# Three routing batches of 20, 8 and 4 tiles in a fused attention and expert kernel, in place of two of 20 and 12

## The chip, the cores and the metric

The kernel runs on one core of a Trainium2 chip. A core has a matrix engine (PE, with its weight loads shown as PEld), a vector engine (DVE), a scalar engine (ACT), a general engine (POOL, also called GpSimd) and a queue engine (SP) that starts DMA transfers. The metric is the time of one execution on the device, in microseconds (us). Each time below is a median of three runs unless it says that it belongs to the profiled execution.

## The reference

Four sequences of 1024 rows of 256 numbers (4096 rows, or 32 tiles of 128 rows) go through a cross-attention block and then through a layer of eight experts. Only the routing part matters here:

```
xt = layernorm(x).reshape(N, D)              # N = 4096, D = 256
scores = softmax(xt @ Wr, axis=-1)           # 8 experts
G, idx = top_k(scores.T, k)                  # k = 1024 rows for each expert
X_in = xt[idx]
h = gelu(X_in @ W1 + b1);  X_e = h @ W2 + b2
out[idx] += G * X_e;  out += x
```

## The kernel before

The attention block runs over eight blocks ("chunks") of 512 rows, that is four tiles each. The routing of the first five chunks (20 tiles) is begun inside the eighth chunk's loop. The tail behind the loop, written out by hand, finishes the last two blocks: block 6 is normalised by ACT, turned by PE (`ROUTE_TURNED`), and its router logits come in `ROUTED[0]`, which ACT copies to `logits` (L904). Block 7 is done in two halves `h` of two tiles: DVE adds the residual and takes statistics (L1739 to L1753), POOL makes the deviations `veps` and `rstd` (L2077, L2081), DVE normalises (`x2n`, L1761), PE turns (L1304), ACT and DVE copy to `x2T` (L910, L1769), PE makes the logits (L1275, `ROUTED[1]`), and DVE copies those to `logits` (L1771). That last copy raises `logits_ready` to the number for which every engine waits in `attention_over`.

Then comes the routing. `softmax(first, end)` works on a range of tiles: DVE takes the maximum over the experts (L1610) and subtracts it (L1612), ACT takes the exponential (`exponents`, L794), DVE sums (L1616), takes the reciprocal (L1619) and multiplies (L1621). The scores of four tiles are then copied sixteen times each so that 16 rows of a turned tile hold one expert (`copied(k)` from `replicated(k)`, 512 columns; `k` is the chunk). PE turns these copies (`turn_scores`, L1141), and `take_spread(k)` (L800 on ACT, L1628 on DVE) brings them from PSUM to `spread`, which ends as 128 x 4096.

The threshold of each expert is found in eight rounds. In each, DVE counts how many scores reach a candidate in one part of `spread` (L1797), ACT does the same in the rest with a sign function (L933), PE sums within each expert, and the next candidate follows. Round 0 uses candidates that are constants, so the first 20 tiles are counted early (`early_count`, L1645), and their count is handed to round 0's count as its start value `early`. `FIRST_SCAN` is the number of columns that DVE counts in round 0 and ACT takes what is left; `C_START` holds the constant that makes up for ACT's sign sums.

PE's clock is kept up by `keep_awake(n)`, which issues n matmuls of 128x512 whose result nobody reads (L1237). Semaphores named in the code set the order between engines, and each engine runs its own list in the order in which it is written.

Of the kernel before, what the change touches and what calls it, by code (L numbers as in the profile page):

```python
# [28 lines left out]
P = 128  # L29
# [28 lines left out]
FIRST_SCAN = 864  # L58
# [28 lines left out]
def constants():  # L87
# [32 lines left out]
    for i, act_share in enumerate((N - EARLY * P - FIRST_SCAN, N - SCAN, 0)):  # L120
        c[:, C_START + i] = act_share / 2 - CAP + N * (j == 0)
# [48 lines left out]
def build_kernel(nc, x_d, ctx_d, wq_d, wk_d, wv_d, bq_d, bk_d, bv_d, wr_d, w1_d, b1_d, w2_d, b2_d,  # L170
# [5 lines left out]
    with ctx:  # L176
# [22 lines left out]
        early = sb("early", [P, 1], f32)  # L199
# [480 lines left out]
        def _(act):  # L680
# [110 lines left out]
            def exponents(first, end):  # L791

                act.wait_ge(maxima_taken, 1 if first == 0 else 2)
# [49 lines left out]
            def chunk(b, g, parity, has):  # L843
                for slot in range(3 * NQUAD):
# [33 lines left out]
                    if has["spread"]:  # L878
                        if slot == 2:
                            tally.wait(q_stacked, 16 * 12 * NCH)  # L880
                            exponents(0, EARLY)
# [18 lines left out]
            for d in range(KD):  # L900
# [5 lines left out]
                           ACT.Copy).then_inc(logits_ready, 1)  # L906
            for h, d in ((0, 0), (0, 1), (1, 0)):
# [5 lines left out]
            attention_over(act)  # L913
            exponents(EARLY, NT)
            act.wait_ge(scores_ready, 2)
            act.activation(copied(5), replicated(5), ACT.Copy).then_inc(copies_ready, 1)
            take_spread(5)
            take_spread(7)
            for r in range(ROUNDS - 1):

                first = EARLY * P + FIRST_SCAN if r == 0 else SCAN
# [67 lines left out]
        def _(pe):  # L989
# [324 lines left out]
            keep_awake(12, ROUTE_TURNED[0])  # L1314
# [3 lines left out]
            turn_scores(5, NCH)  # L1318
# [120 lines left out]
        def _(dve):  # L1439
# [165 lines left out]
            def softmax(first, end):  # L1605

                n = end - first
                batch = 1 if first == 0 else 2
                shape = [P, NE, n]
# [4 lines left out]
                   .then_inc(maxima_taken, 1)  # L1614
                dve.wait_ge(exps_ready, batch)
# [15 lines left out]
            def early_scores():  # L1631
# [3 lines left out]
                softmax(0, EARLY)  # L1635
# [6 lines left out]
            def early_count():  # L1642
# [4 lines left out]
                                       ALU.is_ge, ALU.add, accum_out=early[:, 0:1]))  # L1647

# [106 lines left out]
            for h in range(2):  # L1755
# [8 lines left out]
                if h == 1:  # L1764
                    dve.wait_ge(last_x2n, 2)
                    dve.memset(idle[:, :], 0.0).then_inc(x2n_ready, 1)
            dve.wait_ge(last_turned, 3 * KD)
# [10 lines left out]
            softmax(EARLY, NT)  # L1778
            dve.wait_ge(scores_ready, 2)
            dve.tensor_copy(copied(6), replicated(6)).then_inc(copies_ready, 1)  # L1780
            take_spread(6)
            for r in range(ROUNDS):
                if r == 0:
                    dve.wait_ge(spread_ready, NCH)
                    cand, first, end = cf[:, C_CAND:C_CAND + 1], EARLY * P, EARLY * P + FIRST_SCAN
                    start = early[:, 0:1]
# [218 lines left out]
        def _(pool):  # L2005
# [77 lines left out]


# [8 lines left out]
            pool.wait_ge(scores_ready, 2)  # L2093
            pool.tensor_copy(copied(7), replicated(7)).then_inc(copies_ready, 1)
# [107 lines left out]
```

## Time and profile before

| what | value |
|---|---|
| median of 3 runs | 759.44 us (758.99 to 759.69) |
| the profiled execution, its own time | 757.73 us |
| its span, from first to last instruction | 755.9 us |
| PE busy | 700.7 us, 93% |
| DVE busy | 598.2 us, 79% |
| POOL busy | 412.5 us, 55% |
| ACT busy | 394.4 us, 52% |
| mean granted PE clock | 0.973 |

Times in the views are microseconds from the start of the span. The attention part with its tail ends at about 316 us, the routing lasts until about 357 us, when the first gather of rows is asked for, and the eight experts fill what is left. The profiled execution lies 1.7 us under the median of the runs; 1.8 us of its own time are outside its span.

### The profile page before, as it was taken

The numbers are of one execution on the slowest core, as the hardware profiler recorded it, in microseconds if no ns is written. First come the engines' busy times: TensorE is split into PE (matmuls) and PEld (weight loads), VectorE is DVE, ScalarE is ACT, GpSimd is POOL, SyncE is SP. The second block draws the span as 40 slices with busy tenths as digits, with TensorE's granted clock in tenths as the row PEclk, the third lists the DMA queues.
The fourth block names the chain that finished last, engine by engine and source line by source line (L and its number), as shares of the span: only waits on it lengthen the run. The fifth ranks groups of instructions, "written<-read, shape, count | busy, mean of one in ns | idle before, by whom it ended". The sixth has DMA issues, their size and how long they took to land.

```text
span 755.9 us, 13074 instructions
## 1 busy us (share of the span) xinstructions
PE 700.7 (93%) x4045; PEld 476.0 (63%) x4049; DVE 598.2 (79%) x1297; ACT 394.4 (52%) x783; POOL 412.5 (55%) x433
## 2 busy tenths in 40 slices
PE   8799999999999999813999999999999999999996
PEld 4444444544554534502678788787887878878885
DVE  6876878977887886688897978969789698895762
ACT  4556677776768676361271552715527245263440
POOL 1355576666757583411528378284682855827225
PEclk9999999999999999965999999999999999999999
DMA  9554472737354460400325145251451614515114
GB/s 240 139 147 118 108 203 71 196 85 215 83 136 110 126 222 4 143 1 0 112 78 132 23 127 103 75 134 21 125 104 52 155 22 119 104 42 117 24 11 46
DMA packets 58714, 76.93 MB, mean 102 GB/s; under 512 B 7185, under 2 KB 46097, under 8 KB 58641
## 3 DMA queue, kind: packets, MB, share of 16 engines
q1 hardware_dynamic: 45904, 58.85, 27.9%
q0 software_dynamic: 12288, 16.79, 12.9%
q10 hardware_dynamic: 480, 0.79, 0.5%
q8 instruction: 21, 0.34, 0.2%
q14 instruction: 21, 0.16, 0.1%
HBM read 38.12 MB, written 16.78 MB: 73 GB/s over the span
## 4 chain that ended last, share of the span: by engine, by line
PE 81%; DVE 10%; issue 3%; DMA 2%; POOL 2%; ACT 2%; SPq 1%; DVEq 0%; POOLq 0%; ACTq 0%
PE bank L1397 24%; PE bank L1415 16%; PE bank L1420 8%; PE bank L1073 5%; PE bank L1054 5%; PE bank L1091 4%; PE bank L1087 3%; PE bank L1038 3%; PE bank L1096 3%; DVE copies L1797 2%; PE bank L1376 2%; DVE maxes L1530 2%; PE bank L1025 1%; PE bank L1111 1%; DVE bn L1457 1%
## 5 line engine op out<-in xcount | busy, mean ns | idle before, releaser
L1397 PE MATMUL bank<-xt,w1s 128*128 128x512 f32 x768 | 187.3, 398 | 0.0
L2035 POOL TENSOR_TENSOR sq<-ex 128x512 f32<-128x512 f32 x128 | 138.8, 1101 | 84.2 <-ACT ex L751 83.8
L1415 PE MATMUL bank<-w2s,hid 128*128 128x512 f32 x512 | 183.9, 402 | 0.0
L1397 PEld LDWEIGHTS bank<-xt,w1s 128*128 128x128 f32 x768 | 142.2, 188 | 31.2
L1420 PE MATMUL bank<-w2s,hid 128*128 128x256 f32 x512 | 133.3, 281 | 0.0
L966 ACT ACTIVATE hact<-bank,b1c 128x512 f32<-128x512 f32 x128 | 88.4, 690 | 84.9 <-PE bank L1397 83.4
L2145 POOL DMA_INDIRECT out_dram<-y,tok_now x64 | 115.9, 1812 | 14.6 <-issue 10.9
L1530 DVE TENSOR_REDUCE maxes<-bank 128x3 f32<-128x462 f32 (+1 forms) x192 | 101.2, 577 | 18.3 <-PE bank L1054 18.1
L2125 POOL TENSOR_TENSOR carrier<-carrier 128x1 f32<-128x1 f32 x72 | 34.4, 477 | 140.4 <-DVE tok_next L1919 100.4
L1415 PEld LDWEIGHTS bank<-w2s,hid 128*128 128x128 f32 x512 | 94.3, 188 | 17.9
L1420 PEld LDWEIGHTS bank<-w2s,hid 128*128 128x128 f32 x512 | 96.8, 189 | 4.6
L1953 DVE TENSOR_TENSOR hid<-hact,hid 128x512 fp32r<-128x512 f32 x128 | 88.4, 690 | 2.2
L751 ACT ACTIVATE ex<-bank 128x512 f32<-128x512 f32 x128 | 73.2, 593 | 30.1 <-PE bank L1073 29.6
L956 ACT ACTIVATE xt<-bank 128x512 fp32r<-128x512 f32 x32 | 19.0, 599 | 133.1 <-PE bank L1376 133.1
L1967 DVE SCALAR_TENSOR_TENSOR y<-bank,gate_now,y 128x256 f32<-128x256 f32 x64 | 31.0, 484 | 63.2 <-PE bank L1415 63.2
L2135 POOL DMA_INDIRECT xg<-x2n_rows,tok_next x64 | 66.3, 1035 | 19.1 <-issue 18.8
L1949 DVE CAST hid<-hact 128x512 fp32r<-128x512 f32 x128 | 72.2, 564 | 4.8 <-ACT hact L966 3.7
L1073 PE MATMUL bank<-qs,ks 128*128 128x512 f32 x192 | 73.4, 427 | 0.8 <-DMA qs<-qhi 0.8
L1054 PE MATMUL bank<-kbd,qhi 128*128 128x462 f32 (+1 forms) x192 | 69.6, 403 | 4.2 <-DVE maxes L1530 3.1
L1054 PEld LDWEIGHTS bank<-kbd,qhi 128*128 128x128 f32 x192 | 34.3, 191 | 48.2 <-DVE maxes L1530 40.8
L751 ACT ACTIVATE ex<-bank,cf 128x512 f32<-128x512 f32 x64 | 43.7, 683 | 26.8 <-PE bank L1073 26.8
L1073 PEld LDWEIGHTS bank<-qs,ks 128*128 128x128 f32 x192 | 32.9, 188 | 39.1 <-ACT ex L751 20.6
(210 smaller groups left out, 1014.2 us busy)
## 6 DMA issues: line engine op xcount, KB each, us to landing
w1raw<-w_dram SPq DMA_DIRECT2D x8, 1024.0 KB, 5.3
w2raw<-w_dram SPq DMA_DIRECT2D x8, 1024.0 KB, 5.4
qs<-qhi SPq DMA_DIRECT2D x60, 128.0 KB, 3.4
ks<-kst SPq DMA_DIRECT2D x96, 48.0 KB, 2.0
xc<-x_dram SPq DMA_DIRECT2D x8, 512.0 KB, 3.9
xr<-x_dram SPq DMA_DIRECT2D x8, 512.0 KB, 4.7
out_dram<-x SPq DMA_DIRECT2D x8, 512.0 KB, 5.0
x2n_rows<-x2n SPq DMA_DIRECT2D x8, 512.0 KB, 3.6
```

Of the source, the lines that this page charges most:

```text
L751: act.activation(ex[:, (quad % 2) * 6 + n, :], SCB[n % 2][:, :], ACT.Exp, scale=scale)\
L966: act.activation(hact[:, k % 4, :], HIDB[k % 4][:, :], ACT.Gelu, bias=b1c[:, k % MT:k % MT + 1]).then_inc(gelu_done, 1)
L1054: pe.matmul(banks[k % len(banks)][:, 0:n * L2], qhi[:, et, t * P:(t + 1) * P], kbd[:, et, j:j + n, :].rearrange("p j n -> p (j n)"), start ...
L1073: pe.matmul(SCB[n % 2][:, :], ks[:, pair, part * P:(part + 1) * P], qs[parity][:, pair, :], start=True, stop=True).then_inc(score_full, 1)
L1397: last = pe.matmul(HIDB[k % 4][:, :], w1s[a][:, at:at + P], xt[b][:, d, h * CT:(h + 1) * CT], start=(i == 0 and d == 0), stop=(i == 2 and ...
L1415: last = pe.matmul(YB[n % 2][:, :].rearrange("p (a d) -> p a d", a=2), hid[0][:, m, n * P:(n + 1) * P], w2s[:, :, m * D:(m + 1) * D], star ...
L1420: pe.matmul(YB[n % 2][:, 0:D], hid[1][:, m, n * P:(n + 1) * P], w2s[:, 0, m * D:(m + 1) * D], start=False, stop=False)
L1530: dve.tensor_reduce(maxes[:, t, et * HPT + j:et * HPT + j + n], banks[k % len(banks)][:, 0:n * L2] .rearrange("p (j n) -> p j n", n=L2), A ...
L1949: step(dve.tensor_copy(hid[0][:, m, cols], hact[:, k % 4, :]))
L1953: dve.tensor_tensor(hid[1][:, m, cols], hact[:, k % 4, :], hid[0][:, m, cols].bitcast(f32), ALU.subtract)\
L2035: pool.tensor_tensor(sq[:, (quad % 2) * 4 + 2 * i + part, :], e, e, ALU.mult)\
L2145: pool.indirect_dma_start(out_d[:, :], bass.IndirectOffsetOnAxis(tok_now[:, n:n + 1], axis=0), y[:, n, :], None, compute_op=ALU.add)\
```

## The change

The late routing of 12 tiles is split in two batches: tiles 20 to 27 (chunks 5 and 6) and tiles 28 to 31 (chunk 7). The logits of chunk 6, the last that the batch of 8 tiles needs, come from `ROUTED[0]`. On DVE, the maximum and the subtraction of the 8 tiles stand between the two halves of block 7's normalisation, and the rest of their softmax stands behind the second half. Their copies go to ACT and POOL ahead of `attention_over`, and PE turns them right behind block 7's logits, ahead of `keep_awake`, which gets 5 matmuls in place of 12. After `attention_over` only four tiles go through the softmax; DVE makes their copy, ACT takes all three turned chunks to `spread`, and a new `second_count` on DVE counts the 8 tiles with `early` as its start value. Round 0 has 512 columns left, of which DVE counts 288 and ACT 224 (before: 1536, as 864 and 672).

```diff
-FIRST_SCAN = 864
+ROUTED_FIRST = 28
+FIRST_SCAN = 288
@@ ScalarE
             act.activation(logits[:, (NCH - 2) * TPC:(NCH - 1) * TPC, :], ...
+            exponents(EARLY, ROUTED_FIRST, 2)
             for h, d in ((0, 0), (0, 1), (1, 0)):
...
-            attention_over(act)
-            exponents(EARLY, NT)
             act.wait_ge(scores_ready, 2)
             act.activation(copied(5), replicated(5), ACT.Copy).then_inc(copies_ready, 1)
-            take_spread(5)
-            take_spread(7)
+            attention_over(act)
+            exponents(ROUTED_FIRST, NT, 3)
+            for k in range(5, NCH):
+                take_spread(k)
@@ TensorE
             last.then_inc(routed, 1)
-            keep_awake(12, ROUTE_TURNED[0])
+            turn_scores(5, ROUTED_FIRST // TPC)
+            keep_awake(5, ROUTE_TURNED[0])
             attention_over(pe)
-            turn_scores(5, NCH)
+            turn_scores(ROUTED_FIRST // TPC, NCH)
@@ VectorE
+            def second_count():
+
+                dve.wait_ge(spread_ready, ROUTED_FIRST // TPC)
+                step(dve.tensor_scalar(above[:, 12 * 2 * P:16 * 2 * P], spread[:, EARLY * P:ROUTED_FIRST * P],
+                                       cf[:, C_CAND:C_CAND + 1], early[:, 0:1],
+                                       ALU.is_ge, ALU.add, accum_out=early[:, 1:2]))
+                settle()
@@ VectorE, the two halves of block 7
-                if h == 1:
+                if h == 0:
+                    dve.wait_ge(logits_ready, NCH - 1 + PRIMED["logits_ready"])
+                    best_taken(EARLY, ROUTED_FIRST)
+                else:
                     dve.wait_ge(last_x2n, 2)
                     dve.memset(idle[:, :], 0.0).then_inc(x2n_ready, 1)
+                    softmax(EARLY, ROUTED_FIRST, 2)
@@ VectorE, behind attention_over
-            softmax(EARLY, NT)
-            dve.wait_ge(scores_ready, 2)
-            dve.tensor_copy(copied(6), replicated(6)).then_inc(copies_ready, 1)
-            take_spread(6)
+            best_taken(ROUTED_FIRST, NT)
+            softmax(ROUTED_FIRST, NT, 3)
+            dve.wait_ge(scores_ready, 3)
+            dve.wait_ge(copies_ready, 7)
+            dve.tensor_copy(copied(7), replicated(7)).then_inc(copies_ready, 1)
+            second_count()
@@ GpSimd
+            pool.wait_ge(scores_ready, 2)
+            pool.tensor_copy(copied(6), replicated(6)).then_inc(copies_ready, 1)
             attention_over(pool)
...
-            pool.wait_ge(scores_ready, 2)
-            pool.tensor_copy(copied(7), replicated(7)).then_inc(copies_ready, 1)
+            pool.wait_ge(scores_ready, 3)
```

`best_taken` is the first half of the old `softmax` (L1610 and L1612 of before).

The order on DVE before the change, from the first normalisation of block 7 to the first round (each row is line, operation, output from inputs, shape; the line numbers are those of each kernel):

```order
L1761 TENSOR_SCALAR x2n<-x,mv,rstd 128x256 x4
L1766 MEMSET idle 128x1
L1769 COPY x2T<-bank 128x256
L1771 COPY logits<-bank 128x32
L1610 TENSOR_REDUCE best<-logits 128x12
L1612 TENSOR_TENSOR scores<-logits,best 128x8x12
L1616 TENSOR_REDUCE best<-exps 128x12
L1619 RECIPROCAL best<-best 128x12
L1621 TENSOR_TENSOR scores<-exps,best 128x8x12
L1780 COPY copies<-scores 128x512
L1628 TENSOR_SCALAR spread<-bank 128x512
L1797 TENSOR_SCALAR copies,count<-spread,cf,early 128x864
```

The same engine and place with the change, up to the copy of the last logits:

```order
L1775 TENSOR_SCALAR x2n<-x,mv,rstd 128x256 x2
L1611 TENSOR_REDUCE best<-logits 128x8
L1613 TENSOR_TENSOR scores<-logits,best 128x8x8
L1775 TENSOR_SCALAR x2n<-x,mv,rstd 128x256 x2
L1783 MEMSET idle 128x1
L1621 TENSOR_REDUCE best<-exps 128x8
L1624 RECIPROCAL best<-best 128x8
L1626 TENSOR_TENSOR scores<-exps,best 128x8x8
L1787 COPY x2T<-bank 128x256
L1789 COPY logits<-bank 128x32
```

And behind that copy:

```order
L1611 TENSOR_REDUCE best<-logits 128x4
L1613 TENSOR_TENSOR scores<-logits,best 128x8x4
L1621 TENSOR_REDUCE best<-exps 128x4
L1624 RECIPROCAL best<-best 128x4
L1626 TENSOR_TENSOR scores<-exps,best 128x8x4
L1800 COPY copies<-scores 128x512
L1658 TENSOR_SCALAR copies,early<-spread,cf,early 128x1024
L1817 TENSOR_SCALAR copies,count<-spread,cf,early 128x288
```

Five instructions on 8 tiles moved ahead of the copy of the last logits, the turned chunk that DVE took to `spread` went to ACT, and a count of 1024 columns stands in front of one of 288.

The order on PE before, at block 7's last logits (`wr,x2T`) and what follows:

```order
L1275 MATMUL bank<-wr,x2T 128x32 x8
L1237 MATMUL bank<-cb 128x512 x12
L1141 MATMUL bank<-cf,copies 128x128 x12
L1321 MATMUL bank<-enough,cb 128x1 x2
```

And with the change:

```order
L1277 MATMUL bank<-wr,x2T 128x32 x8
L1143 MATMUL bank<-cf,copies 128x128 x8
L1239 MATMUL bank<-cb 128x512 x5
L1143 MATMUL bank<-cf,copies 128x128 x4
L1324 MATMUL bank<-enough,cb 128x1 x2
```

Eight of the twelve turning matmuls moved ahead of the idle matmuls, and seven of those are gone.

## Rows read from the trace of the kernel before

**Rows 1.** The page's chain that ended last, its shares of the span by engine
```profile
PE 81%; DVE 10%; issue 3%; DMA 2%; POOL 2%; ACT 2%; SPq 1%; DVEq 0%; POOLq 0%; ACTq 0%
```

**Rows 2.** Timeline of DVE, 309 to 324: start, duration, instruction, idle before and releaser
```profile
312.40 0.73 DVE L1761 TENSOR_SCALAR x2n<-x,mv,rstd 128x256 f32<-128x256 f32 x2 [0.59 <-POOL rstd L2081]
313.89 0.42 DVE L1769 COPY x2T<-bank 128x256 f32<-128x256 f32 x1 [0.62 <-PE bank L1304]
316.25 0.25 DVE L1610 TENSOR_REDUCE best<-logits 128x12 f32<-128x96 f32 x1
316.54 0.32 DVE L1612 TENSOR_TENSOR scores<-logits,best 128x96 f32<-128x96 f32 x1
317.27 0.32 DVE L1616 TENSOR_REDUCE best<-exps 128x12 f32<-128x96 f32 x1 [0.41 <-ACT exps L794]
317.88 0.26 DVE L1621 TENSOR_TENSOR scores<-exps,best 128x96 f32<-128x96 f32 x1
318.18 0.43 DVE L1780 COPY copies<-scores 128x512 f32<-128x512 f32 x1
321.39 1.17 DVE L1797 TENSOR_SCALAR_CACHE_REDUCE copies<-spread,cf,early 128x864 bf16<-128x864 f32 x1 [0.38 <-ACT spread L800]
323.49 2.47 DVE L1797 TENSOR_SCALAR_CACHE_REDUCE copies<-spread,tried,cf 128x2112 bf16<-128x2112 f32 x1
```

**Rows 3.** Timeline of PE, 309 to 324
```profile
314.12 1.87 PE L1275 MATMUL bank<-wr,x2T 128*128 128x32 f32 x16
315.82 2.75 PE L1237 MATMUL bank<-cb 128*128 128x512 bf16 x12
319.22 1.50 PE L1141 MATMUL bank<-cf,copies 128*128 128x128 f32 x12 [0.64 <-POOL copies L2094]
```

**Rows 4.** Timeline of ACT, 309 to 324
```profile
310.37 0.20 ACT L904 ACTIVATE logits<-bank 128x32 f32<-128x32 f32 x1 [2.06 <-PE bank L1275]
312.75 0.66 ACT L910 ACTIVATE x2T<-bank 128x256 f32<-128x256 f32 x2 [2.18 <-PE bank L1304]
319.88 0.60 ACT L800 ACTIVATE spread<-bank 128x512 f32<-128x512 f32 x1 [1.08 <-PE bank L1141]
320.76 0.60 ACT L800 ACTIVATE spread<-bank 128x512 f32<-128x512 f32 x1 [0.28 <-PE bank L1141]
321.39 0.85 ACT L933 ACTIVATE copies<-spread,cf 128x672 bf16<-128x672 f32 x1
```

**Rows 5.** Timeline of POOL, 309 to 324
```profile
309.53 1.15 POOL L2081 TENSOR_TENSOR rstd<-veps,minus_half 128x2 f32<-128x2 f32 x1
311.63 0.74 POOL L2081 TENSOR_TENSOR rstd<-veps,minus_half 128x2 f32<-128x2 f32 x1
318.21 0.87 POOL L2094 COPY copies<-scores 128x512 f32<-128x512 f32 x1 [0.35 <-DVE scores L1621]
```

**Rows 6.** Timeline of DVE, 272.8 to 276.5: the softmax of the first 20 tiles
```profile
272.89 0.29 DVE L1610 TENSOR_REDUCE best<-logits 128x20 f32<-128x160 f32 x1
273.21 0.44 DVE L1612 TENSOR_TENSOR scores<-logits,best 128x160 f32<-128x160 f32 x1
274.12 0.43 DVE L1616 TENSOR_REDUCE best<-exps 128x20 f32<-128x160 f32 x1 [0.46 <-ACT exps L794]
274.89 1.06 DVE L1621 TENSOR_TENSOR scores<-exps,best 128x160 f32<-128x160 f32 x1
275.98 1.15 DVE L1638 COPY copies<-scores 128x512 f32<-128x512 f32 x1
```

**Rows 7.** Stretches: us; busy PE, PEld, DVE, ACT, POOL; granted clock; DMA share; GB/s
```profile
358.00:360.00 2.00, 2.00 (x8) 0.89 (x7) 0.79 (x3) 0.00 (x0) 1.70 (x2) 0.50 0.04 10
360.00:362.00 2.00, 2.00 (x11) 0.93 (x10) 1.85 (x6) 0.00 (x0) 1.45 (x2) 0.99 0.37 121
```

**Rows 8.** Timeline of PE, 353 to 400
```profile
359.58 4.07 PE L1237 MATMUL bank<-cb 128*128 128x512 bf16 x17
365.43 1.09 PE L1376 MATMUL bank<-cf,xg 128*128 128x128 f32 x8 [1.79 <-DMA xg<-x2n_rows,tok_next]
```

More of the change, by code:

```diff
@@ L119, in constants @@
     c[:, C_MANTISSA] = j * 2.0 ** 19 - 2.0 ** 27 - 2.0 ** 23
-    for i, act_share in enumerate((N - EARLY * P - FIRST_SCAN, N - SCAN, 0)):
+    for i, act_share in enumerate((N - ROUTED_FIRST * P - FIRST_SCAN, N - SCAN, 0)):
         c[:, C_START + i] = act_share / 2 - CAP + N * (j == 0)
@@ L198, in build_kernel @@
         logits = sb("logits", [P, NT, NE], f32)
-        early = sb("early", [P, 1], f32)
+        early = sb("early", [P, 2], f32)
         att = ExitStack()
@@ L789, in split_w1, with exponents @@
                                    ACT.Copy).then_inc(w1hi_ready, 1)
-            def exponents(first, end):
-                act.wait_ge(maxima_taken, 1 if first == 0 else 2)
+            def exponents(first, end, batch):
+                act.wait_ge(maxima_taken, batch)
                 act.activation(exps[:, :, first:end], scores[:, :, first:end], ACT.Exp)\
@@ L880, in chunk @@
                             tally.wait(q_stacked, 16 * 12 * NCH)
-                            exponents(0, EARLY)
+                            exponents(0, EARLY, 1)
                         if slot == 7:
@@ L911, in _ @@
                    .then_inc(last_x2T, 1)
-            attention_over(act)
-            exponents(EARLY, NT)
             act.wait_ge(scores_ready, 2)
             act.activation(copied(5), replicated(5), ACT.Copy).then_inc(copies_ready, 1)
-            take_spread(5)
-            take_spread(7)
+            attention_over(act)
+            exponents(ROUTED_FIRST, NT, 3)
+            for k in range(5, NCH):
+                take_spread(k)
             for r in range(ROUNDS - 1):
-                first = EARLY * P + FIRST_SCAN if r == 0 else SCAN
+                first = ROUTED_FIRST * P + FIRST_SCAN if r == 0 else SCAN
                 if r == 0:
@@ L1603, in _, with best_taken @@
             turned = logits[:, :, :].rearrange("p t e -> p e t")
[L1605 to L1609, printed above, removed]
+            def best_taken(first, end):
+                shape = [P, NE, end - first]
                 step(dve.tensor_reduce(best[:, 0, first:end], logits[:, first:end, :], AX, ALU.max))
@@ L1614, in softmax @@
                    .then_inc(maxima_taken, 1)
+            def softmax(first, end, batch):
+                shape = [P, NE, end - first]
                 dve.wait_ge(exps_ready, batch)
@@ L1634, in early_scores @@
                 dve.wait_ge(q_stacked, 16 * 12 * NCH)
-                softmax(0, EARLY)
+                best_taken(0, EARLY)
+                softmax(0, EARLY, 1)
                 dve.wait_ge(scores_ready, 1)
@@ L1784, in _ @@
                     dve.wait_ge(spread_ready, NCH)
-                    cand, first, end = cf[:, C_CAND:C_CAND + 1], EARLY * P, EARLY * P + FIRST_SCAN
-                    start = early[:, 0:1]
+                    cand, first, end = cf[:, C_CAND:C_CAND + 1], ROUTED_FIRST * P, ROUTED_FIRST * P + FIRST_SCAN
+                    start = early[:, 1:2]
                 else:
```

## The prediction

> **What bounds the kernel now.** I read first the page's chain that ended last [rows 1]: PE holds 81% of it and DVE 10%. PE's share is attention and experts, which the change leaves alone. DVE's share is mostly the routing, where PE has next to nothing to do. Next I followed the engines one by one through 309 to 324 us, since every edit falls there.
>
> In that stretch one thread sets the end. PE makes the last logits until 315.99 (314.12 + 1.87) [rows 3]; DVE starts the softmax of 12 tiles at 316.25 and ends it at 318.14 (317.88 + 0.26) [rows 2]. Three engines then make one copy each, and the slowest is POOL's, 318.21 + 0.87 = 319.08 [rows 5]. PE starts to turn at 319.22, released by that copy [rows 3]. ACT brings the last turned chunk to `spread` from 320.76 to 321.36 [rows 4], and DVE, released by it, counts from 321.39 to 322.56 [rows 2]. So 6.31 us pass from 316.25 to the end of round 0's count, and seven later counts follow one on another. If this count ends earlier by x, everything behind it moves by x: the first gather hangs on the list, the list on the threshold.
>
> The reader should also see three pieces of free time ahead of 316.25, since the change fills them. DVE idles 0.59 us until 312.40, waiting for POOL's `rstd`, and 0.62 us until 313.89, waiting for PE [rows 2]. ACT idles 2.18 us until 312.75 [rows 4]. PE passes 2.75 us with twelve matmuls that nobody needs [rows 3]. The logits of block 6 are in place at 310.57 (310.37 + 0.20) [rows 4], so the batch of 8 tiles can begin well ahead of where it now does.
>
> **Part 1, what goes in between the steps of block 7.** DVE is free at 311.81 (312.40 - 0.59). The maximum and the subtraction are bounded by rows on both sides of my reading: 12 tiles took 0.25 and 0.32 us [rows 2], 20 tiles 0.29 and 0.44 us [rows 6]. Eight tiles fewer thus save 0.04 and 0.12 us, four fewer half of it, so 8 tiles take 0.23 and 0.26 us. With a gap of 0.04 between them this is 0.53 us against a hole of 0.59 us: it ends at about 312.36, and the second `x2n` starts at 312.40 as before. Its wait on `logits_ready` is met 1.2 us early.
>
> The hole was made by POOL's `rstd`, and I don't take it as fixed. The same instruction took 1.15 us at 309.53 and 0.74 us at 311.63 [rows 5], which are 0.41 us apart; at 309.53 DVE was running additions of two SBUF inputs. Now the subtraction, which has two SBUF inputs as well, falls on the second `rstd`. If POOL is held, `x2n` starts later, and PE's transposes with it, which before the change began right behind it. From 0 to 0.41 us can be lost on the path here. Only 0.26 us of subtraction meet the last half of `rstd`, so I take 0.1 us, nearer to nothing.
>
> The Trainium skill, page "GPSIMD Engine Reference", section Specifications, says that the SBUF interfaces are shared with VectorE, with contention when the DVE instruction has two SBUF inputs. The two durations of `rstd` agree with it. By that rule alone the overlap of 0.26 us would be lost in full and the sum would be 0.16 us smaller than the one below.
>
> The exponential of 8 tiles goes to ACT at about 312.45 and takes less than the 0.41 us that DVE waited for the 12-tile one [rows 2], so ACT is free again by 312.8, against 312.75 when `x2T` wanted it; this can cost 0.1 us of a step that isn't last (the direct logits start at 314.12 and their second half, at about 315.0, needs the later copies). The rest of the 8 tiles' softmax starts on DVE at 313.27, when the memset is over. For 12 tiles the sum and the reciprocal took 0.61 us from start to start, for 20 tiles 0.77 [rows 2, 6]; for 8 it is 0.53, and the multiplication is 0.23: it ends at about 314.06. DVE's copy of `x2T`, queued behind it, then starts at 314.10 in place of 313.89 and ends at 314.52. Its reader is the second half of the last logits, and PE gets there at about 315.0. The 0.2 us are hidden with 0.5 us to spare; if ACT's exponential were late by more than that, the rest would show one for one.
>
> ACT and POOL then copy chunks 5 and 6, 0.87 us for POOL, until 314.97. PE reaches the eight transposes at 315.99, 1 us later. They take 8/12 of 1.50 us, 1.0 us, and five idle matmuls at 2.75/12 take 1.15 us: PE is free at 318.15. POOL's memsets start as before behind `attention_over`.
>
> **Part 2, what is left behind 316.25.** A batch of 4 tiles costs less than one of 12 by one step of eight tiles: 0.04 and 0.12 us for maximum and subtraction, 0.05 for the wait on the exponential (0.46 against 0.41), 0.16 for sum and reciprocal, and for the multiplication a value between those of the others, 0.07 (its 20-tile row, 1.06 us, ran beside POOL's squares and isn't used) [rows 2, 6]. Together 0.44: scores at 317.70 instead of 318.14. If small instructions don't shrink this way, 0 is the lower bound.
>
> DVE's copy of chunk 7 runs 317.74 to 318.17 at the 0.43 us of the row [rows 2]. Beside POOL's squares such a copy took 1.15 us [rows 6], the upper bound; before the change the copy and POOL's ran at once and DVE's took 0.43, so I take that. PE starts the last four transposes 0.14 us after the copy as before (319.08 to 319.22), 318.31, and ACT takes the chunk 0.66 us later (319.22 to 319.88), from 318.97 to 319.57 [rows 3, 4].
>
> ACT has meanwhile done the exponential of 4 tiles (until about 317.0) and taken chunks 5 and 6 at 0.60 us each [rows 4], until 318.25. So `second_count` starts on DVE at 318.28. The counts of 864 and 2112 columns took 1.17 and 2.47 us [rows 2]: 1.04 ns a column. 1024 columns are 1.34 us, until 319.62; with a gap of 0.04, 288 columns are 0.57 us, from 319.66 to 320.23. ACT's share starts at 319.60; it is 224 columns, between 0.28 us (in proportion to the 0.85 us for 672) and 0.85 us, and ends between 319.9 and 320.5. I take the middle, which DVE's end covers.
>
> **The sum.** Round 0's count ends at 320.23 and not at 322.56: 2.33 us earlier. Less the 0.1 us of part 1 this is 2.2 us, on the profiled execution 757.73 - 2.2 = 755.5, its span 753.7. The rounds, the list and the experts have the same instructions as before, so the same 2.2 us go off the median of the runs, which lies 1.7 us above that execution: 759.44 - 2.2 = 757.2 us.
>
> Cost bounds: 0.31 more on `rstd`, 0.44 on a batch that doesn't shrink, 0.65 on a contested copy (from 318.17 to 318.89, of which ACT's takes had hidden 0.07), 0.3 on ACT's share. All together leave 2.2 - 1.7 = 0.5 us. Upwards there is little: the 0.1 us on `rstd` and a second count that starts sooner by 0.1 to 0.2; I set 2.7 us as the most.
>
> **The rivals.** A change under 0.2%, 1.5 us here, can't be told from none with this kernel's runs.
>
> *The cover is thinner than it looks.* POOL's `rstd` is held by the new subtraction (0.41 us lost in full) and the copy of chunk 7 meets POOL's first cast of the gates, which waits for the same scores, and takes 1.15 us. Gain 2.33 - 0.41 - 0.65 = 1.3 us, time 758.2. For it speaks the pair of `rstd` rows and the 1.15 us row; against it, that the DVE copy at 318.18 ran at full speed beside a POOL copy.
>
> *It doesn't move the end.* The 2.2 us come back as a wait further on, for instance for weights or for the rows that are gathered, so 759.4. Against it: DVE and PE follow each other without a hole until the list is done, and the first weights were asked for before the last block.
>
> *The clock, on the other side.* The clock stands at 0.50 of full (1.2 GHz) at 358 to 360 and at 0.99 (2.4 GHz) from 360 [rows 7], after PE has been busy with the list and idle matmuls. PE now falls idle earlier, has seven idle matmuls fewer before it, and comes back earlier. If the clock returned so late that it misses the matmuls ahead of the first expert, the 17 idle matmuls would take twice 4.07/17, 0.48 us each or 8.1 us, from 359.58 - 2.2 = 357.4 to 365.5. Now they end at 363.65, and the transposes behind them wait 1.79 us for gathered rows, until 365.43 [rows 8]; moved by 2.2 us, PE is wanted at 363.2, so 2.3 us are lost. Ten more idle matmuls stand before the expert's first (in the code, `keep_awake(10, HIDB[0])`) and lose 2.4. 4.7 - 2.2 = 2.5 us slower, 761.9. It decides from where the clock comes back some 6 us later against its surroundings than it does now. Speaks against it: the drop itself is harmless, since the rounds hang on DVE, and the work that brings the clock back is unchanged.
>
> The Trainium skill, page "TensorE: Matmul & The Clock Gate", section "What's actually happening", says that the watching isn't reset when a kernel starts, so the point of return varies from run to run. The spread of the runs before, 0.7 us, shows that this kernel hardly feels it.
>
> **Chances.** The forecast (gain 1.7 to 2.7 us): 0.66. Thinner cover (0.5 to 1.7 us): 0.20, of which about a third is still above 1.5 us. No move: 0.08. The clock: 0.06. So faster by over 0.2% 0.73, within it 0.21, slower 0.06. The range takes in the forecast and most of the thinner cover, 756.5 to 758.8, and leaves out some 0.15.
>
> **What would show it.** Right: two DVE instructions on 8 tiles in the hole before the second `x2n`, which starts at 312.4 to 312.5; the last logits' copy at 316.0 to 316.2; the two counts back to back; round 0's count over at about 320.3; every later count the same distance behind. Wrong: `rstd` over 1 us; DVE waiting for ACT's exponential behind the memset long enough to push the logits' copy; a copy of chunk 7 over 1 us; PE waiting for gathered rows longer than 1.79 us, which would mean that what follows isn't bound by the routing; or a clock still at 0.50 at 362.

## The result, and the profile after

The changed kernel took 754.84 us, median of 4 runs (754.6 to 755.14); the kernel before took 759.22 us, median of 4 (758.35 to 759.69), on the same chip. The ratio is 0.9947 with an interval of 0.9927 to 0.9968: faster, by 4.4 us and not by 2.2, and under the predicted range. The profiled execution took 754.64 us. These lines are from its page: the span, then each engine's busy time, share of the span and instructions.

```profile
span 752.8 us, 13074 instructions
PE 700.0 (93%) x4042; PEld 474.9 (63%) x4042; DVE 600.2 (80%) x1303; ACT 394.4 (52%) x785; POOL 410.9 (55%) x433
PE 83%; DVE 9%; issue 3%; ACT 2%; POOL 1%; DMA 1%; ACTq 1%; SPq 0%; DVEq 0%; POOLq 0%
```

The last line is the chain that ended last, which answers to [rows 1]: DVE's share is a point less, and so are DMA's and POOL's. The next views of the changed kernel answer to [rows 2 to 5]. In this execution everything from block 7 on stands 0.79 us earlier than before, 0.75 of it from a shorter opening (below), so distances are to be compared and not times. DVE's timeline (start, duration, instruction, idle before with its releaser):

```profile
310.93 0.21 DVE L1611 TENSOR_REDUCE best<-logits 128x8 f32<-128x64 f32 x1
311.18 0.27 DVE L1613 TENSOR_TENSOR scores<-logits,best 128x64 f32<-128x64 f32 x1
311.60 0.73 DVE L1775 TENSOR_SCALAR x2n<-x,mv,rstd 128x256 f32<-128x256 f32 x2 [0.16 <-POOL rstd L2101]
...
315.23 0.19 DVE L1789 COPY logits<-bank 128x32 f32<-128x32 f32 x1 [1.71 <-PE bank L1277]
315.45 0.19 DVE L1611 TENSOR_REDUCE best<-logits 128x4 f32<-128x32 f32 x1
316.69 0.19 DVE L1626 TENSOR_TENSOR scores<-exps,best 128x32 f32<-128x32 f32 x1
316.92 0.43 DVE L1800 COPY copies<-scores 128x512 f32<-128x512 f32 x1
317.26 1.33 DVE L1658 TENSOR_SCALAR_CACHE_REDUCE copies<-spread,cf,early 128x1024 bf16<-128x1024 f32 x1
318.87 0.57 DVE L1817 TENSOR_SCALAR_CACHE_REDUCE copies<-spread,cf,early 128x288 bf16<-128x288 f32 x1 [0.27 <-ACT spread L801]
319.49 0.59 DVE L1830 SCALAR_TENSOR_TENSOR enough<-count 128x1 bf16<-128x1 f32 x1
320.80 2.47 DVE L1817 TENSOR_SCALAR_CACHE_REDUCE copies<-spread,tried,cf 128x2112 bf16<-128x2112 f32 x1
...
354.00 0.16 DVE L1939 SCALAR_TENSOR_TENSOR tok_next<-packed 128x8 uint32<-128x8 f32 x1
```

The same three landmarks in DVE's timeline of the kernel before (the copy of `logits`, the first comparison, the first `tok_next`):

```profile
316.02 0.19 DVE L1771 COPY logits<-bank 128x32 f32<-128x32 f32 x1 [1.71 <-PE bank L1275]
322.61 0.16 DVE L1810 SCALAR_TENSOR_TENSOR enough<-count 128x1 bf16<-128x1 f32 x1
356.68 0.16 DVE L1919 SCALAR_TENSOR_TENSOR tok_next<-packed 128x8 uint32<-128x8 f32 x1
```

PE's timeline, the last twelve transposes and the five idle matmuls between them:

```profile
315.02 1.07 PE L1143 MATMUL bank<-cf,copies 128*128 128x128 f32 x8
315.93 1.24 PE L1239 MATMUL bank<-cb 128*128 128x512 bf16 x5
317.49 0.63 PE L1143 MATMUL bank<-cf,copies 128*128 128x128 f32 x4 [0.32 <-DVE copies L1800]
```

And POOL's, with the second `rstd` and two of the five instructions that split the scores into parts ("the gates"):

```profile
310.82 0.75 POOL L2101 TENSOR_TENSOR rstd<-veps,minus_half 128x2 f32<-128x2 f32 x1
316.95 0.87 POOL L2118 CAST gate<-scores 128x256 bf16<-128x256 f32 x1
319.33 0.72 POOL L2121 TENSOR_TENSOR gate_rest<-gate_rest,gate 128x256 f32<-128x256 f32 x1
```

Two things are to be seen. First, round 0's count is over at 319.44 (318.87 + 0.57), and it would have been at 321.77 had nothing changed (322.56 - 0.79): the 2.33 us of the sum, to a hundredth. The batch of 8 tiles lies in the hole in front of the second `x2n`, the batch of 4 has its scores 1.65 us behind the start of the copy of `logits` (my sum had 1.68), and the two counts take 1.33 and 0.57 us. Second, the instruction behind the count, the comparison that writes `enough`, takes 0.59 us. In round 1 of this same execution and in all rounds of the kernel before it takes 0.16 us. POOL's subtraction (`gate_rest`) runs from 319.33 to 320.05, over it, and the comparison ends at 320.08.

I measured each profile by the same stretches. Their later landmarks are the first `tok_next` (the row numbers with which the first gather starts), the first transposes of gathered rows (`xg`), and the first `hact` (the first output of an expert's first layer). From the last copy of `logits` to the start of round 0's comparison it was 6.59 us before and is 4.26 us; from there to the first `tok_next`, 34.07 before and 34.51 now; from `tok_next` to the first gathered rows' transposes 8.75 and 8.46; everything after the start of these 390.47 and 390.34 (4.69 to the first `hact` and 385.78 behind it, and 4.68 and 385.66). The first exponential of block 0 started at 28.22 and now at 27.47, and from it to the copy of `logits` 287.80 and 287.76 us passed. The spans are 3.1 us apart: 0.75 in the opening, 1.89 in routing (2.33 less 0.44), 0.29 in the gather, the rest in the two long stretches. The opening has no edit in it.

### The profile page after: what moved, and what is told of

Same layout as the page of the kernel before. It is cut to its first block, busy times and chain, and to the rows that moved or that the text cites. A ratio compares the mean times of both kernels' runs of the same rounds, so it can differ in the third digit from the quotient of the medians.

```text
span 752.8 us, 13074 instructions
## 1 busy us (share of the span) xinstructions
PE 700.0 (93%) x4042; PEld 474.9 (63%) x4042; DVE 600.2 (80%) x1303; ACT 394.4 (52%) x785; POOL 410.9 (55%) x433
## 4 chain that ended last, share of the span: by engine, by line
PE 83%; DVE 9%; issue 3%; ACT 2%; POOL 1%; DMA 1%; ACTq 1%; SPq 0%; DVEq 0%; POOLq 0%
PE bank L1400 24%; PE bank L1418 16%; PE bank L1423 8%; PE bank L1075 5%; PE bank L1056 5%; PE bank L1093 4%; PE bank L1040 4%; PE bank L1089 3%; PE bank L1098 3%; DVE copies L1817 2%; PE bank L1379 2%; DVE maxes L1533 2%; PE bank L1027 1%; PE bank L1113 1%; PE bank L1366 1%
## 5 line engine op out<-in xcount | busy, mean ns | idle before, releaser
L752 ACT ACTIVATE ex<-bank 128x512 f32<-128x512 f32 x128 | 73.1, 593 | 29.3 <-PE bank L1075 28.8
```

The lines of the kernel that those rows point to most:

```text
L752: act.activation(ex[:, (quad % 2) * 6 + n, :], SCB[n % 2][:, :], ACT.Exp, scale=scale)\
```

## Experiments

All kernels below ran twelve times but the last, which ran six times, each against the kernel before on the same chip; the three groups of four shared 35, 35 and 28 runs of it, whose medians were 758.29, 758.5 and 758.44 us. Lines of code are given as edits against the changed kernel where the name begins with `a`, and against the kernel before where it begins with `b`.

**The two kernels again, `b_again` and `a_again`, with no edit.** The 4.4 us were twice what routing gave in the trace, so the comparison came first.

> The kernel before, once more, to see how far the same program moves. Theory A (the routing saves 2.2 us in every run, and the other 2 us between the medians lie upstream, in the opening, where the landing of the stacked queries sets PE's first score at 27.7 or at 26.9): equal to before within 0.1%, with spans between 755.9 and 757.9 and the profile's landmarks moved only before 30 us. Rival B (the rest lies behind the routing, in the return of PE's clock or in the gather): landmarks differ between 355 and 370 us by 1 us or more from the profile at hand.

> The changed kernel once more, five rounds against before. If the difference of medians is what the routing saves and one lucky or unlucky opening, the ratio is between 0.995 and 0.997 (2.2 to 3.5 us); if 4.4 us are real, it is 0.9942 again. The landmark of round 0's count stands 4.0 us behind the copy of the last logits (315.45 to 319.45) in any case.

`b_again`: 757.87 us (756.99 to 759.98), ratio 1.0002 (0.999 to 1.0015). `a_again`: 756.02 us (754.21 to 758.87), ratio 0.9975 (0.996 to 0.9989). One program on one chip spreads over 4 us, and the spread of 0.7 us in three runs told nothing of it. Among the 35 runs of the kernel before beside these, 12 lie between 756.44 and 757.38 us and 15 above 758.9 (what I expected of `b_open12`, below, says 17, which is wrong). The ratio is a little above my 0.995 to 0.997. Its gain of 0.25%, 1.9 us (0.8 to 3.0 by the interval), is what routing shows in the profile of `a_again`: 4.26 and 34.51 us against 6.58 and 34.08 in that of `b_again`. Theory A and rival B were both right in part: in the profile of `b_again` the opening was 0.84 us shorter (27.38 against 28.22), and 1.0 us more passed between the first and the second transposes of gathered rows (6.87 against 5.89).

**Where the 2.33 us come from, `b_split` and `a_onecount`.** The first adds to the kernel before only the three softmaxes (the function for 8 tiles between `x2n` and `x2T`, batch numbers); copies, transposes and counts stay as they were. The second keeps all of the change but the second count:

```diff
-FIRST_SCAN = 288
+FIRST_SCAN = 864
...
             dve.tensor_copy(copied(7), replicated(7)).then_inc(copies_ready, 1)
-            second_count()
```

> The kernel before with only the softmax split into 20, 8 and 4 tiles; copies, transposes, takes and round 0's count stay as before, all behind the last softmax. From the start of the last logits' copy to the start of round 0's comparison the kernel before takes 6.59 us. If the smaller batch is worth what rows of 12 and 20 tiles say, this is 6.15 us here (0.44 less), and the 8 tiles in between cost nothing: the second x2n still starts within 0.2 us of POOL's rstd, as in the changed kernel. Rival: small instructions don't shrink, or the inserted ones delay the last logits; then 6.4 to 6.6. Against before 0.44 us is 0.06% and can't be told in the medians; the profile decides.

> The changed kernel without second_count: round 0 counts 864 columns on DVE and 672 on ACT as before, all behind the last take. Expected from the last logits' copy to round 0's comparison 4.8 us (the last take ends 3.5 behind the copy, then 1.17 of counting), against 4.26 with the second count and 6.59 before. So early copies and transposes with DVE's faster copy are worth 6.15 - 4.8 = 1.35 us and the second count 0.5. If the comparison then starts as POOL's subtraction ends, it takes 0.16 us and not 0.59, and the kernel loses only 0.1 us against the changed one: what the second count wins is then given back in that one wait. Rival: the 0.59 us is a property of the instruction's place and stays; then 0.5 us are lost.

`b_split`: 757.76 us (756.84 to 759.67), ratio 0.999 (0.9977 to 1.0004). `a_onecount`: 757.05 us (755.67 to 759.29), 0.9983 (0.9968 to 0.9998). The intervals don't part them, but the traces do. DVE's timeline of `b_split`:

```profile
316.72 0.19 DVE L1788 COPY logits<-bank 128x32 f32<-128x32 f32 x1 [1.71 <-PE bank L1277]
321.62 1.17 DVE L1815 TENSOR_SCALAR_CACHE_REDUCE copies<-spread,cf,early 128x864 bf16<-128x864 f32 x1 [0.38 <-ACT spread L801]
322.83 0.16 DVE L1828 SCALAR_TENSOR_TENSOR enough<-count 128x1 bf16<-128x1 f32 x1
```

DVE's timeline of `a_onecount`:

```profile
318.01 0.19 DVE L1789 COPY logits<-bank 128x32 f32<-128x32 f32 x1 [1.71 <-PE bank L1277]
321.56 1.17 DVE L1816 TENSOR_SCALAR_CACHE_REDUCE copies<-spread,cf,early 128x864 bf16<-128x864 f32 x1 [1.44 <-ACT spread L801]
322.78 0.16 DVE L1829 SCALAR_TENSOR_TENSOR enough<-count 128x1 bf16<-128x1 f32 x1
```

From the copy to the comparison: 6.59 before, 6.11 with three batches, 4.77 with the copies, transposes and DVE's own copy of chunk 7 as well, 4.26 with all. So the smaller batch is worth 0.48 us (my term was 0.44), the second count 0.51, and all that lies between 1.34: the earlier copies and transposes, the last copy on DVE and seven idle matmuls fewer. The experiments below price the last two of these each by itself. But in `a_onecount` the comparison takes 0.16 us, since it starts at 322.78, when POOL's subtraction (until 322.84) has 0.06 us left. From the copy of `logits` to `tok_next` it needs 4.77 + 34.08 = 38.85 us, the changed kernel 4.26 + 34.51 = 38.77: the second count gives back 0.43 of its 0.51 us.

**POOL and the comparison, `a_gates_late`, `a_gates_end`, `a_poolcopy`.** The first two move POOL's five gate instructions off the comparison of round 0; the third lets POOL make the last copy again, in the changed order.

```diff
             pool.wait_ge(scores_ready, 3)
+            pool.wait_ge(unit_ready, 1)
+            pool.tensor_scalar(next_up[:, :, :].rearrange("p r k -> p (r k)"), cb[:, B_NEXT:B_ALL],
+                               unit[:, 0:1].bitcast(f32), 1.0, ALU.mult, ALU.mult)\
+                .then_inc(steps_ready, 1)
+            pool.wait_ge(feasible, ROUNDS - 1)
             rest = scores
```

This is `a_gates_end`, with the four moved lines taken out behind the gates; `a_gates_late` has it without the wait on `feasible`. `a_poolcopy`:

```diff
-            dve.wait_ge(scores_ready, 3)
-            dve.wait_ge(copies_ready, 7)
-            dve.tensor_copy(copied(7), replicated(7)).then_inc(copies_ready, 1)
             second_count()
...
             pool.wait_ge(scores_ready, 3)
+            pool.wait_ge(copies_ready, 7)
+            pool.tensor_copy(copied(7), replicated(7)).then_inc(copies_ready, 1)
```

> The changed kernel with POOL's splitting of the gates placed behind the step table (next_up) and not ahead of it. In the changed kernel DVE's one-column comparison after round 0's count took 0.59 us and not 0.16, with POOL's subtraction of two inputs from 319.33 to 320.05 on top of it. If the two engines' shared access to SBUF made this wait, it is 0.16 again and the routing is 0.4 us shorter, unless a later comparison falls on the moved work. If it was anything else, it stays 0.59 and nothing moves. Nothing else should move, since the gates are wanted only at about 348.

> The changed kernel with POOL's splitting of the gates placed under the last count of 4096 columns (4.5 us long), where DVE makes no small instruction of two inputs. With the split behind next_up the first comparison fell from 0.59 to 0.16 us and the third rose to 0.31. Expected here: all seven comparisons 0.16 us, from the last logits' copy to tok_next 0.43 us less than in the changed kernel (34.07 and not 34.51 behind the first comparison), and 0.06% less time, which the median can't show. If POOL's work delays the list instead, values wait for the gates at about 348 and the distance from tok_next to the first comparison is longer than 34.1.

> The changed kernel with the last copy (chunk 7) on POOL, as before, in place of DVE. The copy takes 0.87 us there in place of 0.43 (0.61 if nothing meets it), so the last take ends 0.2 to 0.5 us later. Before the last take DVE has slack: the second count is over 0.27 us before it. So round 0's comparison starts 0.2 to 0.5 us later, 4.45 to 4.75 behind the last logits' copy. POOL's casts and subtractions are moved back by the copy as well, so the comparison may miss them and take 0.16 us: then tok_next comes at the same distance behind the last logits as in the changed kernel (38.77), or up to 0.2 earlier.

`a_gates_late`: 755.59 us (754.44 to 758.48), ratio 0.9967 (0.9952 to 0.9981). `a_gates_end`: 755.83 (754.36 to 758.15), 0.9972 (0.9957 to 0.9986). `a_poolcopy`: 756.87 (755.14 to 759.04), 0.9982 (0.9968 to 0.9997). In `a_gates_end` the comparison is back at its old length. DVE's timeline:

```profile
321.46 0.57 DVE L1817 TENSOR_SCALAR_CACHE_REDUCE copies<-spread,cf,early 128x288 bf16<-128x288 f32 x1 [0.27 <-ACT spread L801]
322.08 0.16 DVE L1830 SCALAR_TENSOR_TENSOR enough<-count 128x1 bf16<-128x1 f32 x1
```

In `a_gates_late` the first comparison took 0.16 and the third 0.31 us, for the gates now lay over that round: a cast this time (329.20 to 329.81), which the comparison (329.36 to 329.67) did not outlast. In `a_poolcopy` I had expected that the comparison might miss the subtraction. The copy moved the subtraction back by 0.31 us and the comparison by 0.21, so one lay over the other again. POOL's timeline:

```profile
319.18 0.61 POOL L2114 COPY copies<-scores 128x512 f32<-128x512 f32 x1
321.87 0.72 POOL L2120 TENSOR_TENSOR gate_rest<-gate_rest,gate 128x256 f32<-128x256 f32 x1
```

and DVE's, which is behind it:

```profile
321.31 0.57 DVE L1814 TENSOR_SCALAR_CACHE_REDUCE copies<-spread,cf,early 128x288 bf16<-128x288 f32 x1 [0.53 <-ACT spread L801]
321.93 0.68 DVE L1827 SCALAR_TENSOR_TENSOR enough<-count 128x1 bf16<-128x1 f32 x1
```

The subtraction ends at 322.59, the comparison at 322.61, and from the copy of `logits` to `tok_next` pass 39.04 us, not 38.77. In the profiles of `a_again` and `a_open_awake`, which keep the changed kernel's order here, the first comparison took 0.59 us again. In the ten other profiles, before and after the change alike, where no subtraction lay over it (or only its last 0.06 us), it was 0.16; in `a_awake12` it was so even under a cast of the gates. That the copy is on DVE is worth 0.21 us (4.47 against 4.26). The gates at the end win 0.43 us in the trace; twelve runs can't show so little.

**The idle matmuls, `a_awake12` and `b_awake5`.** Seven fewer of them are part of the change, and I had given them no price.

```diff
-            keep_awake(5, ROUTE_TURNED[0])
+            keep_awake(12, ROUTE_TURNED[0])
```

This is `a_awake12`; `b_awake5` has the same edit the other way round, 12 to 5, in the kernel before.

> The changed kernel with the 12 idle matmuls of before behind the first eight transposes. If PE's queue is what they cost: they end at about 317.2 + 7 x 0.21 = 318.7, the last four transposes start 1.2 us later than at 317.49, and ACT's last take, hence round 0's count, is later by 1.2 us; 755.9. If idle matmuls hide behind the copy and the second count, no change. If their number matters for the clock, the clock falls later than in the changed kernel (about 320) and the time moves by more than 1.5 us.

> The kernel before with 5 idle matmuls in place of 12 behind the last logits, and nothing else. PE waits 0.64 us for POOL's copy behind them already, so no time on that path: from the last logits' copy to round 0's comparison 6.59 us again, ratio 1.000 within 0.0015. Rival (the idle matmuls matter through the clock): the clock falls before the twelve transposes at about 319, they take up to twice their 1.50 us, and the comparison comes 0.5 to 1 us later.

`a_awake12`: 757.26 us (755.06 to 759.39), ratio 0.9989 (0.9975 to 1.0003). `b_awake5`: 760.02 us (757.41 to 762.11), ratio 1.002 (1.0005 to 1.0035). In `a_awake12` PE is still busy with them when chunk 7's copy is in place, and count and comparison come 1.0 us later (5.26 against 4.26), so 1.0 of the 2.33 us hangs on the seven that are gone; the comparison then misses POOL's subtraction and takes 0.16 us, so 0.56 us are lost. `b_awake5` is where my expectation fell. PE's timeline:

```profile
317.62 1.24 PE L1237 MATMUL bank<-cb 128*128 128x512 bf16 x5
321.01 2.51 PE L1141 MATMUL bank<-cf,copies 128*128 128x128 f32 x12 [2.15 <-POOL copies L2094]
```

and the same kernel in stretches (us; busy PE, PEld, DVE, ACT, POOL; granted clock; DMA share; GB/s):

```profile
320.00:321.00 1.00, 0.00 (x0) 0.02 (x1) 0.40 (x1) 0.60 (x1) 1.00 (x2) 1.00 0.22 43
321.00:322.00 1.00, 0.99 (x6) 1.00 (x7) 0.00 (x0) 0.15 (x1) 0.92 (x2) 0.66 0.00 0
322.00:324.00 2.00, 1.52 (x8) 1.12 (x6) 0.69 (x1) 0.89 (x2) 1.79 (x4) 0.50 0.03 8
```

With 2.15 us of idle time in front of them the twelve transposes take 2.51 us where they took 1.50 [rows 3], at a granted clock that falls to 0.50 under them (1.2 GHz) where it had been 1.00 (2.4 GHz), and round 0's comparison starts 1.0 us later (7.58 against 6.59). So seven idle matmuls could not be cut in the kernel before. In the changed one they can: the transposes of chunk 7 come 0.32 us behind the last idle one, and the granted clock over them is 1.00 (316 to 318).

**The opening, `a_open_awake` and `b_open12`.** Among the profiles with ten idle matmuls at the start, five of eleven have the first exponential at 29.8 to 30.1 us, the others at 27.4 to 28.8. The late ones have slow first matmuls. PE's timeline of `a_gates_end`:

```profile
6.75 2.42 PE L1004 MATMUL bank<-ctxT,wk 128*128 128x154 f32 x8 [0.86 <-DMA bq<-bq_dram]
8.97 2.50 PE L1151 MATMUL bank<-ex 128*128 128x512 bf16 x7
```

and that of the changed kernel:

```profile
6.62 1.31 PE L1004 MATMUL bank<-ctxT,wk 128*128 128x154 f32 x8 [0.73 <-DMA bq<-bq_dram]
7.77 1.67 PE L1151 MATMUL bank<-ex 128*128 128x512 bf16 x7
```

```diff
-            stay_awake(10)
+            stay_awake(12)
...
             scores_for_maxima(4, OPENING, MAXB_FIRST, FIRST_GROUPS)
+            stay_awake(7, SCB[1])
             maxima()
```

`a_open_awake` has both edits, `b_open12` the first alone.

> The changed kernel with idle matmuls in two holes of the opening: 12 in place of 10 at the start, and 7 more ahead of the first transposes of the maxima, where PE stands idle from about 20.3 to 22.2 us. Theory (the runs of one and the same kernel differ by up to 4 us because PE's clock falls or comes late in the opening, by chance): the clock is at its upper level from 22 to 28 us, the first exponential starts at 26.5 to 27 us (27.4 to 30.1 in five profiles so far), the median is 1 to 2 us lower and the spread of twelve runs, 4.7 us in the last comparison, is smaller. Rival (the opening hangs on the landing of the stacked queries and keys, whose time varies by itself): first exponential still at 27.2 or later, the same median and the same spread.

> The kernel before with one edit: 12 idle matmuls in place of 10 at the very start, so that PE isn't idle while it waits for the first loads (5.9 to 6.6 us). Of ten profiles three have the eight matmuls of the first key projection at 2.42 us and not 1.31, seven idle matmuls behind them about 1 us longer too, and their first exponential at 30.0 to 30.1 us, against 27.4 to 28.8 in the other seven; and 35 runs of the kernel before fall in two groups around 757 and 759.4. Theory: the clock's rise waits on whether PE is busy around 6 us, so this edit removes the slow opening: no or almost no run above 759 (17 of 35 of the kernel before are), median 757.0 to 757.6 and the ratio 0.998 to 0.999. Rival: the two groups come from elsewhere (loads, the tail): still a third or more of the runs above 759, ratio 1.000.

`a_open_awake`: 756.16 us (754.65 to 757.58), ratio 0.9972 (0.9959 to 0.9986). `b_open12`: 758.17 us (757.13 to 762.75), ratio 1.0002 (0.9985 to 1.0018). None of the three profiles with twelve (these and `best`) has the slow first matmuls, and the highest run of `a_open_awake` lies 1.3 us under that of `a_again`. Its median isn't lower, though, and 5 of the 12 runs of `b_open12` are still above 758.9 us. That the slow first matmuls alone make the upper group of runs is therefore wrong. The profiled execution of `b_open12` is itself one of the upper ones (759.41 us), with its first eight at 1.31 us.

The profile of `a_awake12` shows another such place, and so does that of `b_open12`. PE's timeline of `a_awake12` at the first expert:

```profile
362.76 1.47 PE L1379 MATMUL bank<-cf,xg 128*128 128x128 f32 x8 [1.94 <-DMA xg<-x2n_rows,tok_next]
364.01 3.67 PE L1239 MATMUL bank<-cb 128*128 128x512 bf16 x10
```

PE's timeline of the changed kernel there:

```profile
362.46 1.09 PE L1379 MATMUL bank<-cf,xg 128*128 128x128 f32 x8 [1.45 <-DMA xg<-x2n_rows,tok_next]
363.39 2.32 PE L1239 MATMUL bank<-cb 128*128 128x512 bf16 x10
```

Stretches of `a_awake12`:

```profile
360.00:363.00 3.00, 1.06 (x6) 0.44 (x5) 2.17 (x7) 0.00 (x0) 2.39 (x3) 1.00 0.31 90
363.00:366.00 3.00, 3.00 (x13) 1.71 (x12) 1.80 (x4) 1.19 (x2) 2.39 (x3) 0.55 0.98 315
```

After a wait of 1.94 us for gathered rows the clock falls a second time, to 0.55 in the mean of 363 to 366, and ten idle matmuls take 3.67 us in place of 2.32. The first `hact` starts 6.37 us behind the first transposes and not 4.69: 1.7 us lost. This happened in two of fourteen profiles, once in a variant of each kernel, and is no part of the change. The length of the wait alone doesn't decide it: PE waited 1.94 us in `b_again` too, and its ten idle matmuls took 2.32.

**All of it together, `best`.** The changed kernel with the gates at the end, both edits of the opening, and 20 idle matmuls in place of 17 ahead of the first expert.

```diff
-            keep_awake(17, HIDB[0])
+            keep_awake(20, HIDB[0])
```

> The changed kernel with what the runs so far point to: the gates split under the last count (0.43 us), 12 idle matmuls at the start and 7 in the opening's second hole, and 20 in place of 17 ahead of the first gathered rows. If the slow opening is gone and the rest adds up, the median is 1.0 to 1.6 us below the changed kernel's in runs on one chip, about 0.9955 of before, and no run is above 757.5. If the 20 idle matmuls are too many (the clock late), the rows wait for them and the first expert starts up to 0.7 us later.

755.58 us (754.49 to 756.59, 6 runs), ratio 0.996 (0.9946 to 0.9975): the lowest ratio of the twelve, with an interval that overlaps that of `a_again`. Its comparison takes 0.16 us and its first `hact` stands 4.69 us behind the first transposes, but 6.96 us pass between the first and the second transposes of gathered rows, where most profiles have 5.9. `b_again` (6.87) and `a_poolcopy` (6.75) have the same. In these three PE waits 0.91, 0.82 and 0.70 us for gathered rows ahead of the second transposes, where it has no such wait in the changed kernel's profile. Why those rows come later is open.

## Why the prediction was right or wrong

**What bounds the kernel: right.** Round 0's count ended 2.33 us sooner, and the list and the first `tok_next` followed it; no wait further on took it back. The wait for gathered rows was 1.45 us and not longer than the 1.79 before.

**`rstd` held by the new subtraction: the term was nothing.** I had 0.1 us with up to 0.41. The second `rstd` took 0.75 us, with 0.27 us of subtraction on it, against 0.74 before, and the second `x2n` kept its place (DVE idle 0.16 us). The place that I had looked at was harmless. The order of the two may matter: at the first `rstd`, 1.15 us in all fourteen profiles, DVE's addition of two inputs had begun 0.1 us earlier, while the subtraction began 0.36 us behind the start of the second. No run puts this to the test.

**The step that failed in the sum is "The rounds, the list and the experts have the same instructions as before, so the same 2.2 us go off".** The same instructions, but with another neighbour: the comparison of round 0 met the gates' subtraction, which had been elsewhere against it, and cost 0.43 us more. Routing gives 2.33 - 0.43 = 1.9 us, which agrees with the 0.9975 of `a_again` (0.8 to 3.0 us). I had named POOL's gates only as a danger to the copy of chunk 7, which ran its 0.43 us undisturbed. The Trainium skill, page "GPSIMD Engine Reference", section Specifications, says that the SBUF interfaces shared with VectorE are contended when the DVE instruction has two SBUF inputs. The comparison has them, and the trace agrees there (0.59 and 0.68 us against 0.16); it doesn't at `rstd`, where the instruction of two inputs was DVE's subtraction and neither lost anything.

**The step that failed in the range is "The spread of the runs before, 0.7 us, shows that this kernel hardly feels it".** Three runs can't show that. The same kernel's 98 later runs go from 756.44 to 761.84 us with medians of 758.3 to 758.5, and the changed one's 12 from 754.21 to 758.87. The 4.4 us come apart so: the medians of `b_again`'s companions and of `a_again` are 2.27 us apart (758.29 - 756.02); the kernel before was 0.93 us above its own level (759.22 - 758.29) and the changed one 1.18 below (756.02 - 754.84); 2.27 + 0.93 + 1.18 = 4.38. The 2.27 lies inside the 0.8 to 3.0 us of `a_again`'s interval. In `a_again` 2 of 12 runs are as low as all four of the first comparison. Were those four drawn like the twelve, all of them would be so low with a chance of about (2/12)^4, under one in a thousand by this estimate, so plain luck is a weak account; something that the runs of one comparison share would be another, and no run here shows it. The later groups ran on two chips, and both showed the same level of the kernel before. Why the first comparison gave 4.4 us therefore stays open. A forecast from this profile could have had the gain within 0.3 us, but not the level of a median of four within 1 us, and its range would have had to say so.

**The rivals.** The thinner cover was wrong at both places it named, though its price of 0.4 us on one of them was paid at a third. That nothing moves was wrong. The clock on the slower side didn't come: it was 0.50 at 320 to 322 and back early enough, 0.64 in the mean of 356 to 358 and 1.00 from 358. The prediction's mechanism, a late clock at the first expert, does exist, but by chance and in variants of either kernel, and cost 1.7 us where it came.

**Parts that lacked a price.** The seven idle matmuls fewer stand in the sum only as the time at which PE is free (318.15). `a_awake12` prices them at 1.0 us of round 0's count, 0.56 us at `tok_next`. What the prediction left out is what fewer of them can do to the clock ahead of the transposes. In the changed kernel that was nothing, with 0.32 us of idle time behind them; in `b_awake5`, with 2.15 us, it was 1.0 us.

## What to carry to other kernels

When a chain on one engine is pulled forward, lay the other engines' unmoved work over it anew: an instruction that met nothing before may land beside one that holds it up, and what a count wins, a comparison behind it can give back. Price idle matmuls twice: by the time for which they keep the engine from the next real ones, and by the wait that fewer of them leave ahead of those. Before a median is forecast to a microsecond, know how far one program's runs lie apart: here 4 us, twice the gain. Twelve runs of one kernel beside 35 of the other still left anything from 0.8 to 3.0 us, and only the same stretches measured in two traces of each gave the size.

## What the runs showed of the hardware

- A DVE instruction on one column per partition with two SBUF inputs took 0.59 and 0.68 us in place of 0.16 when a POOL subtraction with two SBUF inputs had begun 0.16 and 0.06 us earlier; each time it ended within 0.03 us of POOL's (319.33 + 0.72 against 319.49 + 0.59; 321.87 + 0.72 against 321.93 + 0.68). In `a_again` and `a_open_awake` the same two instructions again took 0.59 us and ended within 0.03 us of each other. That reads as DVE waiting until POOL's was over. Under POOL's casts of the gates the comparison took 0.16 us (`a_awake12`, begun 0.38 us behind the cast) and 0.31 (`a_gates_late`, 0.16 us behind it), so not every POOL instruction holds it for its whole length. Where DVE's copy (one input, 0.43 us as ever) and then a count met POOL's first cast of the gates, it was POOL that took longer: 0.87 us, and 0.61 for the next two casts.
- The first eight matmuls of real work, behind the ten idle ones at the start, took 1.31 us or 2.42 us in profiles with the same opening, and the first exponential stood up to 2.75 us later where they were slow (30.13 against 27.38). The Trainium skill, page "TensorE: Matmul & The Clock Gate", section "What's actually happening", says that the watching isn't reset when a kernel starts, which these two lengths in the same program's openings fit; no run here shows that it is their cause.
- In the opening DMA can hide a slow clock. The chain of the changed kernel went through idle matmuls and then work of PE:

```profile
23.87 3.33 PE bank L1151 x9
27.20 0.24 PE bank L1075
```

while the chain of the kernel before went through the stacked queries:

```profile
21.64 5.61 DMA qs<-qhi
27.25 0.47 issue
27.71 0.47 PE bank L1073
```

With seven more idle matmuls there (`a_open_awake`) the granted clock was 1.00 from 22 to 28 us, where the changed kernel had 0.73, 0.50 and 0.91 in the three stretches of 2 us, and the first exponential still started at 27.55 against 27.47: PE waited 0.90 us for the landing of the queries.
